# Context attention: reciprocal roots of K's variances guessed by a power on GpSimd in place of a logarithm and an exponential on ScalarE

## The diff under test

The logarithm and the exponential on ScalarE (step r) go, with their place in its order. At the head of the Newton step GpSimd now adds epsilon in place, then raises to the power -0.5 with a tensor of constants; the rest of the Newton step stays. The wait on the sums moves from ScalarE to GpSimd.

```diff
-    ACT: rp8-- vh7-- sq11-- e8-- kh8-- r5-- vh8-- yh0- rp9-- e9-- kh9-- vh9-- rp10-- sq12-- kh10-- e10--
+    ACT: rp8-- vh7-- sq11-- e8-- kh8-- vh8-- yh0- rp9-- e9-- kh9-- vh9-- rp10-- sq12-- kh10-- e10--
...
-        lnv = sb("lnv", [P, 2, 2, H])
+        minus = sb("minus", [P, 2 * H])
...
+                pool.memset(minus[:, :], -0.5).then_inc(const_ok, 1)
...
                 def newton_step(at, p):
 
                     n, u, nt, r = at.nb * TPAIRS + p, (at.nbp * TPAIRS + p) % 2, len(tiles_of(p)), rows(2 * p)
                     v2, r2, a2, b2 = (t[0:r, u, 0:nt, :] for t in (var, r0, na, nb_))
+                    pool.wait_ge(red_done, at.nb * KT + 2 * p + nt)
+                    pool.tensor_tensor(v2, v2, eps[0:r, 0:nt * H].rearrange("p (t h) -> p t h", h=H), ALU.add)\
+                        .then_inc(ln_done, 1)
+                    pool.wait_ge(ln_done, n + 1)
+                    pool.tensor_tensor(r2, v2, minus[0:r, 0:nt * H].rearrange("p (t h) -> p t h", h=H), ALU.pow)\
+                        .then_inc(r0_done, 1)
                     pool.wait_ge(r0_done, n + 1)
-                    pool.tensor_tensor(a2, v2, eps[0:r, 0:nt * H].rearrange("p (t h) -> p t h", h=H), ALU.add)\
-                        .then_inc(newton[0], 1)
                     pool.tensor_tensor(b2, r2, r2, ALU.mult).then_inc(newton[1], 1)
-                    pool.wait_ge(newton[0], n + 1)
                     pool.wait_ge(newton[1], n + 1)
-                    pool.tensor_tensor(a2, a2, b2, ALU.mult).then_inc(newton[2], 1)
+                    pool.tensor_tensor(a2, v2, b2, ALU.mult).then_inc(newton[2], 1)
...
-                def guess(at, p):
-
-                    n, u, nt, r = at.nb * TPAIRS + p, (at.nbp * TPAIRS + p) % 2, len(tiles_of(p)), rows(2 * p)
-                    act.wait_ge(red_done, at.nb * KT + 2 * p + nt)
-                    act.activation(lnv[0:r, u, 0:nt, :], var[0:r, u, 0:nt, :], ACT.Ln, bias=eps[0:r, 0:1])\
-                        .then_inc(ln_done, 1)
-                    need(act, newton[4], n - 1)
-                    act.wait_ge(ln_done, n + 1)
-                    act.activation(r0[0:r, u, 0:nt, :], lnv[0:r, u, 0:nt, :], ACT.Exp, scale=-0.5).then_inc(r0_done, 1)
```

More of the change, by code:

```diff
@@ L55 @@
     PE: s7- pv5- m2- k11- pv6- s8- m3-
-    ACT: rp8-- vh7-- sq11-- e8-- kh8-- r5-- vh8-- yh0- rp9-- e9-- kh9-- vh9-- rp10-- sq12-- kh10-- e10--
[L57 to L60, removed]
+    ACT: rp8-- vh7-- sq11-- e8-- kh8-- vh8-- yh0- rp9-- e9-- kh9-- vh9-- rp10-- sq12-- kh10-- e10--
+    ACT: rp11-- vh10-- kh11-- sq0- e11-- vh11-- rp12-- sq1- e12-- kh12-- vh12-- e13-- yh1- sq2- rp0-
+    ACT: vh0- kh0- rp1- vh1- sq3- qh-- kh1- vh2- yh2- e0- rp2- sq4- vh3- kh2- e1- sq5- rp3- sq6- vh4-
+    ACT: kh3- e2- rp4- vh5- sq7- kh4- yh3- e3- rp5- vh6- kh5- e4- sq8- rp6- sq9- e5- kh6- e6- rp7- sq10-
+    ACT: kh7- e7-
     DVE: kc2- m10-- hat0- m11-- vl0- kl0- m12-- t-- kc3- rd2- qs-- vl1- rd3- hat1- ql-- kc4- kl1- vl2- kc5-
@@ L291, in _ @@
                 pool.memset(one[:, :], 1.0).then_inc(const_ok, 1)
+                pool.memset(minus[:, :], -0.5).then_inc(const_ok, 1)
                 pool.memset(v[:, :, :, :, 64:66], 1.0).then_inc(ones_ok, 1)
-                pool.wait_ge(const_ok, 2)
+                pool.wait_ge(const_ok, 3)
                 def newton_step(at, p):
@@ L353, in _ @@
                 act.sem_inc(e_done, 1)
-                act.wait_ge(const_ok, 2)
+                act.wait_ge(const_ok, 3)
                 def y_high(at, c):
@@ L428, in step @@
                         square(at, i)
-                    elif kind == "r":
-                        guess(at, i)
                     elif kind == "rp":
```

## The computation

```python
x = x + _L0_xattn_ref(_layernorm(x), ctx_1024, ...)   # the change acts here
x = x + _L0_attn_ref(_layernorm(x), ...)
x = x + _L0_ffn_ref(_layernorm(x), ...)               # mixture of experts
x = x + _L1_xattn_ref(_layernorm(x), ctx_1024, ...)   # and here
x = x + _L1_attn_ref(_layernorm(x), ...)
x = x + _L1_ffn_ref(_layernorm(x), ...)

# inside xattn, with 16 heads of 32
def _ln(t, w, b):
    m = jnp.mean(t, axis=-1, keepdims=True)
    v = jnp.var(t, axis=-1, keepdims=True)
    return (t - m) * jax.lax.rsqrt(v + EPS) * w + b
...
kv = jnp.concatenate([y_main @ Wk + bk, y_main @ Wv + bv], axis=-1)
kv = kv.reshape(b, s2, H, 2 * HD)
k = _ln(kv[..., :HD], kn_w, kn_b)
v = kv[..., HD:]
...
ctx = _attn(qT, k.transpose(0, 2, 1, 3), v.transpose(0, 2, 1, 3))
```

## Where the time went without the edit

| what | value |
|---|---|
| median of three executions | 3173.96 us |
| the profiled execution | 3177.43 us, span 3175.6 us |
| PE busy | 2894.2 us, 91% |
| DVE busy | 2585.9 us, 81% |
| ACT busy | 2282.1 us, 72% |
| POOL busy | 1619.6 us, 51% |
| mean granted TensorE clock | 0.96 of full speed |

### Its profile

One profiled execution on the slowest core, in us unless ns is written; L12 is line 12 of the kernel. 1 busy time (PEld: TensorE's weight loads), 2 busy tenths in 40 slices (PEclk: granted clock), 3 DMA queues, 4 the chain that ended last, 5 costly groups with the idle time before them and its releaser, 6 DMA issues. The chain is left out here.

```text
span 3175.6 us, 86675 instructions
## 1 busy us (share of the span) xinstructions
PE 2894.2 (91%) x34089; PEld 1765.8 (56%) x34089; DVE 2585.9 (81%) x4082; ACT 2282.1 (72%) x4155; POOL 1619.6 (51%) x2006
## 2 busy tenths in 40 slices
PE   7799999999999878789996789999999999977889
PEld 3245555555555556577773335555555555554546
DVE  6699999999999756768875589999999999957752
ACT  5478998988998765346664459989988998973431
POOL 1256776776777542212223237767776776742210
PEclk9899999999999889889998899999999999989989
DMA  3344544444444343358894334444444444421010
GB/s 124 94 82 81 92 84 81 84 87 81 87 83 85 65 138 141 116 183 299 299 302 143 111 76 84 90 81 84 84 85 80 92 84 80 72 77 25 1 72 27
DMA packets 542685, 328.45 MB, mean 103 GB/s; under 512 B 459381, under 2 KB 504565, under 8 KB 536522
## 3 DMA queue, kind: packets, MB, share of 16 engines
q1 hardware_dynamic: 534314, 295.63, 40.4%
q0 software_dynamic: 7680, 25.17, 2.7%
q10 hardware_dynamic: 288, 2.10, 0.2%
HBM read 181.86 MB, written 36.09 MB: 69 GB/s over the span
## 5 line engine op out<-in xcount | busy, mean ns | idle before, releaser
L335 POOL TENSOR_TENSOR a_elo<-a_e 128x1024 f16<-128x1024 f32 x428 | 852.9, 1996 | 301.4 <-ACT a_e L422 297.7
L591 PE MATMUL a_ps_k<-l_wk,a_yh 128*128 128x512 f16 (+1 forms) x1664 | 574.0, 386 | 42.3 <-POOL a_yl L317 36.7
L591 PE MATMUL a_ps_v<-l_wv,a_yh 128*128 128x512 f16 (+1 forms) x1664 | 569.2, 383 | 12.2 <-DVE a_v L482 8.8
L493 DVE TENSOR_REDUCE a_mx<-a_ps_m 128x2 f32<-128x1024 f32 x384 | 467.7, 1218 | 11.4 <-PE a_ps_m L617 10.4
L420 ACT ACTIVATE a_e<-a_ps_t 128x1024 f32<-128x1024 f32 x428 | 410.6, 959 | 22.0 <-PE a_ps_t L651 16.7
L422 ACT ACTIVATE a_e<-a_ps_t 128x1024 f16<-128x1024 f32 x428 | 411.6, 962 | 0.0
L651 PE MATMUL a_ps_t<-a_qb,a_kk 64*128 64x128 f16 (+1 forms) x9672 | 350.5, 218 | 23.0 <-DVE a_qb L517 20.2
L675 PE MATMUL a_ps_o<-a_v,a_e 128*128 128x65 f16 (+1 forms) x3240 | 343.9, 193 | 13.0 <-POOL a_elo L335 12.8
L675 PEld LDWEIGHTS a_ps_o<-a_v,a_e 128*128 128x128 f16 (+1 forms) x3240 | 298.6, 96 | 98.5 <-issue 61.5
L651 PEld LDWEIGHTS a_ps_t<-a_qb,a_kk 64*128 64x128 f16 (+1 forms) x9672 | 286.4, 95 | 103.7 <-DVE a_qb L517 35.4
L677 PE MATMUL a_ps_o<-a_v,a_e 128*128 128x64 f16 (+1 forms) x3240 | 342.8, 194 | 0.0
(11 more groups left out here) (423 smaller groups left out, 5821.1 us busy)
## 6 DMA issues: line engine op xcount, KB each, us to landing
l_land<-in_ctx SPq DMA_DIRECT2D x96, 384.0 KB, 3.7
l_ob<-in_m_w SPq DMA_DIRECT2D x32, 1024.0 KB, 8.0
f_w<-in_m_w SPq DMA_DIRECT2D x32, 512.0 KB, 4.7
eo_dram<-f_e_eo SPq DMA_DIRECT2D x32, 512.0 KB, 4.4
l_land<-in_ctx SPq DMA_DIRECT2D x32, 433.0 KB, 3.9
a_kk<-a_khl SPq DMA_TRANSPOSE x416, 3.1
qs_dram<-p_q SPq DMA_DIRECT2D x32, 128.0 KB, 2.3
dca_dram<-p_od SPq DMA_DIRECT2D x16, 256.0 KB, 2.4
```

Of the source, the lines that this page charges most:

```text
L335: pool.tensor_tensor(rest[0:r, :, 0:w], full[0:r, :, 0:w], high[0:r, :, 0:w], ALU.subtract)\
L493: dve.tensor_reduce(mx[:, g, :, c], ps_m[:, :, :], AX.X, ALU.max).then_inc(mx_done, 1)
L591: m = pe.matmul(out[0:r, :], part[:, n % 2, c, cols], w[:, wpart, c, :], start=(c == 0 and a == 0), stop=(c == KC - 1 and a == 2))
```

## Timing with the edit

The edit cost 32.7% of the run time.

The changed kernel takes 4215.03 us (median of four, 4213.23 to 4215.48), against 3177.22 us of the kernel before beside it: a ratio of 1.3266, 95% interval 1.3244 to 1.3288, slower by 1038 us. The profiled execution's span is 4211.4 us. Of the growth of 1035.8 us between the two spans, 513.7 us have come about by the first step of the expert part (at 1341.28 us before, 1854.99 us after), and the rest comes in the second context attention: each gives about half.

A forecast was written before the change was run, and what follows sets the result against it. TensorE bounded the kernel before; GpSimd, needing 78 us against a turn of 61.3, was to become the bound. About 20 us more on some 30 turns gave +600 us, about 3780; predicted 3800 us, between 3400 and 4300.

The forecast's parts named there:

- What bounds the kernel: Context attentions: TensorE bounds the kernel before, busy 294.04 of 300 us; with the power, GpSimd becomes the bound.
- ScalarE's freed time: Logarithm and exponential leaving ScalarE, about 3.9 us a turn; can give back at most TensorE's idle 2%.
- The power's price: GpSimd's power in the Newton step: 153 ns a value, 5.3 us for 32 values, 34.6 us a turn.
- The steeper price of 226 ns a value: Power on GpSimd, from the four-value row with some 400 ns fixed: 7.6 us, time ending near 4250 us.
- GpSimd's work: GpSimd in a context attention turn: 43 + 35 = 78 us needed, more than the turn of 61.3 us.
- with 2 to 3 us of gaps a turn grows by about 20 us: Context attention turns: GpSimd as bound with small gaps lengthens each by about 20 us, +600 us over some 30 turns.
- What was put at nothing: Outside the full turns: no growth counted; the +600 us came only from some 30 turns over both layers.
- The strongest way to the other side: Seven wide powers need 9 us, fit GpSimd's 18 us slack, time stays about 3172 us; chance within 0.3%: 0.04.

## Afterwards

### Why the direction and the range held, and the likeliest time fell 415 us short

The main cause: the power takes 5.44 us for 128x32 values on GpSimd, 35.5 us for each batch, and it stands in GpSimd's fixed order of steps in front of K's reciprocal root and of the low halves (the fp16 rests of the exponentials and of the context) that TensorE needs. A turn of the pipeline, one batch, went from 61.3 to 94.1 us, and the kernel from 3177 to 4215 us. With a product in the power's place and all else as changed, the kernel takes 3188.3 us: 1027 of the 1038 us go with the power.

- **What bounds the kernel.** The prediction had TensorE as the bound, with ScalarE's freed time, 3.9 us a turn, worth nothing or little. TensorE was the bound before, busy 98% of a turn, and nothing net came back: the kernel with the product has that time freed and is 11.4 us slower than before, not faster.
- **The power's price.** It was put at 153 ns a value, by narrow powers of 548 ns (one value a partition) and 854 ns (three) elsewhere in the kernel: 5.3 us for 32 values, 2.8 us for the short tile, 34.6 us a turn. Measured: 5.44, 2.90 and 35.5 us. The steeper price of 226 ns a value, taken from the four-value power of 1304 ns, is refuted: 5.44 us, not 7.6. Its time of 4250 us lies near the measured one by chance.
- **GpSimd's work.** The prediction had 78 us of work a turn, from 43 before and 35 for the power; it is 79.0 us.
- **The step that failed** is "with 2 to 3 us of gaps a turn grows by about 20 us". GpSimd was to become the bound, almost always busy, and its 18 us of idle time before were taken for room that the power fills. GpSimd doesn't get full: it still idles 15.1 us a turn, and a turn grew by 32.8 us, almost by the power's whole 35.5. In the trace, 28 full turns (14 a layer, between the second and the sixteenth start of GpSimd's step qm) make 917 us of the growth; the prediction had 600 for 30 turns.
- **What was put at nothing** is the time outside the full turns. Ahead of them, while K and V of a layer's first batch are projected and no exponentials run yet, 79 us are lost over both layers (in the first layer the first product with V begins at 227.6 us, 37.6 later than before), and behind them another 40.

So the range held partly by luck: the power's price and GpSimd's work were right, but a turn grew by 32.8 us where 20 were expected, and only the width of the range, whose upper end lies near the time of the refuted price, took that in.

Why the idle time was no room: the program gives each engine its steps in a fixed order, and the four wait for one another in a ring with two buffers at most places. GpSimd idled because it waited for the others' next result, and they can't deliver it while they wait for GpSimd. Its longest wait, once a turn for the first result of a new batch's K, stayed (6.4 us before, 7.7 after), while ScalarE now waits up to 5.6 us at a time for GpSimd's root and TensorE up to 5.8 us for its low halves. The experiments show that the new wait has several forms that cover one another, so that taking away one gives back 84 or 284 of the 1038 us. With the guess back on ScalarE and a power whose result nobody reads behind each root, K's root is early and the kernel still takes 4131.5 us. With the low halves cut to 32 of 512 columns in the changed kernel, GpSimd works only 54.8 us a turn and the kernel still takes 3931.4 us. With both it takes 3715.2 us, a turn of 78.4 us, though GpSimd works 54.6 us a turn and ScalarE doesn't wait for roots: the next low halves stand behind a step of 5.44 us. With the same power cut into pieces of 2.9 us, put between GpSimd's next steps, it takes 3399.5 us. And in the changed kernel a power on half of the values, with a product on the others, costs half of the growth (16.3 of 32.8 us a turn) though GpSimd's work then almost equals the old turn (62.7 against 61.3 us). That the ring of waits is what hands the power's time on is read from the waits; no run gave it more buffers.

The Trainium skill (TensorE: Matmul & The Clock Gate, the section on the array's architectural detail) calls the instruction queues of ScalarE and VectorE strictly first in, first out, and GpSimd's the same within each of its cores. The trace agrees for GpSimd: a low half of 2.13 us started only when the power and the Newton step in front of it had ended, and TensorE waited up to 5.8 us for such a half.

The strongest way to the other side, a wide power that costs little more than the 1.3 us of four values and fits into GpSimd's idle time, didn't come about: it took 5.44 us.

What stays open is how much TensorE's clock adds by itself. Its matmuls take 9.8 us more of a turn at a mean granted clock of 0.88, between its two levels (1.2 and 2.4 GHz), where it was 1.00 (2.4 GHz); the other 23.0 us of a turn's growth are idle time. No run held the clock while the waits stayed.

### What to carry to other kernels

In a pipeline of engines with fixed orders and double buffers, as far as this kernel shows, don't count an engine's idle time as room for a new step. First ask who waits for what stands behind the step in that engine's order. If the engine that bounds the kernel does, charge up to the step's whole duration (here 32.8 of 35.5 us a turn). For the price of a wide tile, the slope between two narrow widths of the same operation came within 3% here (5.3 us for 5.44), while the one width that stood off the line gave 7.6 us. Where a long step can't go elsewhere, cutting it and spreading the pieces can give back much at no less work (316 us here, from 3715 to 3399 us, in a variant whose power stood behind the root and whose low halves were narrow).

### What the runs showed of the hardware that was not expected

The prediction took the power's price from narrow tiles; the runs show that the line holds far beyond them. The power on GpSimd goes by values in a partition, 158 ns for each more (2.91 us for 16, 5.44 us for 32), and a tile of 49 partitions with 16 values takes 2.90 us, the same as one of 128 partitions with 16. By the trace a low half of 1024 values a partition takes 2.13 us on the same engine, 2.1 ns a value: the power is some 75 times as dear. The Trainium skill (GPSIMD Engine Reference, section 3.1) puts a two-input elementwise operation at about 2.6 cycles an element at 1.2 GHz, by estimate 2.2 ns. The low halves, at 2.1 ns, agree with that.

The four-value power stands off this line: 1304 ns before and 1279 ns after, where 548 + 3 x 158 = 1022 ns would be expected. No run looked into it.
